# A two-layer attention and mixture-of-experts kernel: the three-part split of each group's row maxima moves from GpSimd to VectorE

## The chip, the cores and the metric

The kernel runs on one core of a Trainium2 chip, in one launch. The metric is the device time of one execution in microseconds (us), the median of several runs. Engines are called as the profile calls them: PE is TensorE (matmuls; PEld its weight loads), DVE is VectorE, ACT is ScalarE, POOL is GpSimd, SP is SyncE, which here only issues DMAs. A "q" behind a name (POOLq) is that engine's sequencer: waits, semaphore updates, DMA issues.

## What is computed

The input is 16 sequences (batches) of 512 tokens with 128 channels, float32. Two layers follow each other, each with a residual and layernorms around it. Cut to what matters:

```python
# layer 0: attention, 16 heads of 8 channels, rotary q and k, a relative-position bias
att = einsum('bhid,bhjd->bhij', q, k) + bias          # causal mask, scaled by 1/sqrt(8)
y = softmax(att) @ v ;  y @ Wp + bp
x = x + layernorm(attention0(layernorm(x)))
# layer 1: causal attention without bias, then a mixture of 8 experts, 2 per token
h = x1 + attention1(layernorm(x1))
h = h + moe(layernorm(h))                             # silu(h w1) * (h w2) @ w3, top-2 of 8
x = x + layernorm(h)
```

Softmax needs, for each query and head, a number near the maximum of its scores, which is subtracted before the exponential. This kernel finds that maximum exactly, on its own, before it computes the scores a second time for the exponential.

## The kernel before

**The work.** There are 32 attentions, one per batch b and layer l, written `(b, l)`. They follow each other as (0,0), (1,0), (0,1), (2,0), (1,1) and so on. Each has four groups g of four heads, so there are 128 groups. The queries and keys are split into three bfloat16 parts each, so that bfloat16 matmuls give float32 accuracy; the parts go out to DRAM (`q_bounce`, `k_bounce`) and come back stacked along the partitions (`q_stack`, `k_stack`).

**One group** goes through these steps:

- `max`, six pieces: PE computes scores with queries on the partitions (L1143; in layer 1 also the mask, L1149). DVE reads them from PSUM (the tensor `banks`) and leaves the maxima in `top`. In layer 0 it does so with one custom add-and-maximum per head and query tile and a reduction of the far keys (L1684, L1673), in layer 1 with one reduction per piece (L1667).
- `split_max`: the group's maxima, 128 partitions by 16 float32 numbers, are split into three bfloat16 parts in `m_parts`. These are four instructions one after the other, each waiting for the one before: round (L1536), take the rest (L1537), round the rest (L1538), take what is left (L1539). POOL does this step. Then the semaphore `m_split` is raised (L1540).
- `turn_max`: PE waits for `m_split` and transposes the parts (L1154), ACT copies them out of PSUM to `m_rows` (L1377), SP writes them by DMA into rows of `q_stack` (L1006). So the later matmul subtracts the maxima by itself.
- `exp`, six pieces: PE computes the scores with keys on the partitions (L1170, with bias and mask L1176, L1181, L1186), ACT takes the exponential (L1393) into `probs`.
- `values`: PE multiplies `probs` by the values (L1204), ACT copies the result (L1401).

The maxima of a group run two or three groups ahead of its exponentials, so the split, the transposition and the small DMA have that long.

**Beside the groups** run the steps between attentions and those of the experts. On POOL: the sums of the rotary halves (L1519) and the rests of the q and k split (L1522, L1525), the reciprocal roots of the layernorms (L1471, L1472), their application (L1476, four instructions per step) and additions (L1492, L1502, L1512), and the indirect DMAs that sort tokens to experts (`scatter`, L1553) and bring them back (`gather`, L1563). Each scatter first waits until the one before has landed. On DVE: the layernorm statistics (L1612 to L1619), rotary products (L1628, L1630), the scaling of the context (L1694, L1695), the ranking of tokens (L1716 to L1760), the product of the experts' halves (L1808, L1813), the weighted sum (L1821).

**What sets the order.** Every engine runs its steps in one fixed order that the program writes out. Python code makes the five orders before the kernel is built: `every_step` lists all steps in a wanted order, and `in_time` plays a schedule with a price for every step on every engine (`parts_of`) and its prerequisites (`needs`). Each engine takes, at every moment of that schedule, the ready step that stands first in the list, with one queue per kind of step. The schedule also gives out the seven PSUM banks that the PE steps share. On the chip an engine waits at a step whose input isn't there, and everything behind it on that engine waits too. In the list a group's `split_max` stands behind piece 0 of the next group's maxima, `turn_max` behind piece 2.

```python
"split_max": [("pool", 1.0, 0)],
"turn_max": [("pe", 0.25, 0), ("act", 0.35, 0), ("sp", 1.4, 2.0)],
"scatter": [("pool", 1.0, 2.6)],
```

The numbers are the modelled busy time in us and what passes after it until the result is there.

Of the kernel before, what the change touches and what calls it, by code (L numbers as in the profile page):

```python
# [255 lines left out]
def parts_of(step):  # L256
    kind, a = step[0], step[1:]
    if kind == "max":
        b, l, g, i = a
        tile, _, pairs = MAX_PIECES[i]  # L260
        pe = pairs * (0.11 + 0.05 * tile + 0.06 * l) + 0.05
        dve = (0.29, 0.48, 0.69, 0.82)[tile] * 2 * pairs if l == 0 else (0.7, 1.22, 0.95, 1.22)[tile]
        return [("pe", pe, 0), ("dve", dve, 0)]
    if kind == "exp":
        b, l, g, i = a
        tile, _, pairs = EXP_PIECES[i]
        pe = pairs * (0.11 + 0.035 * (3 - tile) + (0.39 if tile < 3 else 0.22) * (l == 0) + 0.06 * l) + 0.05
        return [("pe", pe, 0), ("act", (1.02, 0.81, 1.02, 0.6)[tile], 0)]
    if kind == "values":
        kt = a[3]  # L270
        return [("pe", (1.0, 0.79, 0.58, 0.38)[kt], 0)] + ([("act", 0.6, 0)] if kt == NT - 1 else [])
    if kind == "split":
        b, l, i, stage = a
        if stage == 0:
            return ([("pool", 1.3, 0)] if l == 0 else []) + [("act", 0.63, 0)]
        return [("pool", 1.17, 0), ("act", 0.63, 0)] if stage == 1 else [("pool", 1.17, 0), ("sp", 4.5, 4.0)]
    if kind == "stats":
        return [("dve", 1.5, 0), ("pool", 2.06 if a[1] == 2 else 1.03, 0)]
    if kind == "norm":
        return [("pool", 4.5 if a[1] in (1, 2, 5) else 3.2, 0)]  # L280
    if kind in ("project_k", "project_q"):
        return [("pe", 1.4, 0), ("dve", 1.5, 0)] if a[1] == 0 else [("pe", 0.7, 0), ("act", 0.6, 0)]
    return {
        "split_max": [("pool", 1.0, 0)],
        "turn_max": [("pe", 0.25, 0), ("act", 0.35, 0), ("sp", 1.4, 2.0)],
        "to_channels": [("pe", 1.1, 0), ("act", 0.78, 0)],
        "project_v": [("pe", 1.1, 0), ("act", 0.6, 0)],
        "context": [("pe", 1.6, 0), ("dve", 0.85, 0)],
        "context_back": [("pe", 0.6, 0), ("act", 0.6, 0)],
        "attended": [("pe", 1.1, 0), ("dve", 0.7, 0)],  # L290
        "gate": [("pe", 0.9, 0), ("dve", 2.6, 0), ("act", 0.2, 0)],
        "weigh": [("dve", 1.2, 0)],
        "rank": [("pe", 1.2, 0), ("dve", 0.4, 0)],
        "place": [("dve", 1.3, 0)],
        "plan": [("dve", 4.5, 0)],
        "turn_h": [("pe", 1.1, 0), ("act", 0.78, 0)],
        "up": [("pe", 1.15, 0), ("act", 0.4, 0)],
        "mul": [("dve", 0.86, 0)],
        "down": [("pe", 0.65, 0), ("act", 0.28, 0)],
        "fetch_w": [("sp", 0.6, 3.6)],  # L300
        "fetch_h": [("sp", 0.6, 4.0)],
        "put": [("sp", 0.5, 6.0)],
        "load": [("sp", 0.5, 4.5)],
        "band": [("sp", 50.0, 12.0)],
        "stack_in": [("sp", 1.8, 10.5)],
        "spill": [("sp", 0.5, 5.0)],
        "recall": [("sp", 0.9, 3.5)],
        "store": [("sp", 0.5, 4.0)],
        "clear": [("sp", 0.4, 4.0)],
        "scatter": [("pool", 1.0, 2.6)],  # L310
        "gather": [("pool", 1.0, 2.6)],
        "finish": [("dve", 2.9, 0)],
        "turn_bias": [("pe", 0.5, 0), ("act", 0.6, 0)],
        "split_bias": [("dve", 12.0, 0)],
        "consts": [("dve", 4.0, 0)],
        "blocks": [("sp", 4.0, 2.5)],
    }[kind]


def needs(step, engine, latest):  # L320
# [29 lines left out]
    elif kind == "turn_max":  # L350
# [1 line left out]
        before = [latest(step, "turn_max")]  # L352
        two = latest(before[0], "turn_max") if before[0] else None
        if engine == "pe":
            out.append((("split_max", b, l, g), "pool"))
        if engine == "act" and two:
            out.append((two, "sp"))
        if engine == "sp" and g == 0:
# [55 lines left out]
    elif kind == "max":  # L414
# [1 line left out]
        if engine == "pe" and g == 0 and i == 0:  # L416
            out += [(("stack_in", b, l), "sp"), (("blocks",), "sp")]
        if engine == "dve" and i == 0 and b >= 1:
            out.append((("split_max", b - 1, l, g), "pool"))
        if engine == "dve" and step == ("max", 0, 0, 0, 0):  # L420
            out.append((("turn_bias", H - 2), "act"))
    elif kind == "split_max":
# [273 lines left out]
def sandwich(nc, din, const, out):  # L696
    ctx = ExitStack()
    with ctx:
# [188 lines left out]
        def heads(b, g, i):  # L887

            return (GROUPS * b + g) * NT * GH + HEADS_MAXED[i + 1]
# [40 lines left out]
        with nc.Block() as block:  # L930
# [515 lines left out]
            def _(pool):  # L1446
# [78 lines left out]
                        nc.gpsimd.tensor_tensor(parts[:, 2, :], qk_rest[:, i, :], parts[:, 1, :],  # L1525
                                                ALU.subtract).then_inc(split_done[i], 1)

                def split_max(s, b, l, g):
                    pool.wait_ge(maxed[l], heads(b, g, PIECES - 1) if l == 0 else turn["max", b, 1, g, PIECES - 1])
                    if turn[s] > 2:  # L1530

                        pool.wait_ge(m_turned, turn[s] - 2)
                    by_head = m_parts[:, g % 2, :, :, :, :].rearrange("p e i r t -> p t r e i")
                    whole = top[l][:, g, :, :].rearrange("p t (r e) -> p t r e", e=2)
                    rest = m_rest[:, :, :].rearrange("p t (r e) -> p t r e", e=2)
                    step(nc.gpsimd.tensor_copy(by_head[:, :, :, :, 0], whole))  # L1536
                    step(nc.gpsimd.tensor_tensor(rest, whole, by_head[:, :, :, :, 0], ALU.subtract))  # L1537
                    step(nc.gpsimd.tensor_copy(by_head[:, :, :, :, 1], rest))  # L1538
                    step(nc.gpsimd.tensor_tensor(by_head[:, :, :, :, 2], rest, by_head[:, :, :, :, 1], ALU.subtract))  # L1539
                    pool.engine_nop().then_inc(m_split, 1)  # L1540

                def scatter(s, b, i):
                    pool.wait_ge(placed, b + 1)
                    if i == 0 and b in (SETS[0][0], SETS[1][0]):
# [18 lines left out]
                    nc.gpsimd.indirect_dma_start(y_rows[:, i // NT, i % NT, :], None,  # L1563
                                                 y_sorted[SET_OF[b] % 2], bass.IndirectOffsetOnAxis(ap=rows_y[:, b, i:i + 1], axis=0)).then_inc(gathered, 16)

                parts = {"stats": stats, "norm": norm, "split": split, "split_max": split_max, "scatter": scatter, "gather": gather}
                for s in orders["pool"]:
                    parts[s[0]](s, *s[1:])

# [1 line left out]
            def _(dve):  # L1571
# [80 lines left out]
                def max_piece(s, slot, b, l, g, n):  # L1652
                    tile, pair0, pairs = MAX_PIECES[n]
                    keys = P * (tile + 1)
                    count = 2 * pairs
                    h0 = GH * g + 2 * pair0
                    dve.wait_ge(max_scores[l], turn[s])
                    if n == 0 and b >= 1:
                        dve.wait_ge(m_split, turn["split_max", b - 1, l, g])
                    scores = slot[:, :, 0:keys * pairs].rearrange("p e (r k) -> p e r k", r=pairs)  # L1660
                    if pairs == 1:
                        scores = scores[:, :, 0, :]
                    if l == 1:
                        dst = top[1][:, g, tile, 2 * pair0:2 * pair0 + count].rearrange("p (r e) -> p e r", e=2)
                        if pairs == 1:
                            dst = dst[:, :, 0]
                        nc.vector.tensor_reduce(dst, scores, AX_X, ALU.max).then_inc(maxed[1], 1)  # L1667
                        return
                    if b == 0 and g == 0 and n == 0:
                        dve.wait_ge(bias_copied, H // 2)  # L1670
                    if tile >= 2:
                        fars[0] += 1
                        nc.vector.tensor_reduce(far_max[:, tile - 2, h0:h0 + count], scores[:, :, 0:keys - NEAR], AX_X,  # L1673
                                                ALU.max).then_inc(far_maxed, 1)
                        dve.wait_ge(far_maxed, fars[0])
                    near = min(NEAR, keys)
                    for r in range(pairs):
                        for e in range(2):
                            j = 2 * (pair0 + r) + e
                            h = GH * g + j  # L1680
                            if nears[0] >= NBUF:
                                dve.wait_ge(maxed[0], nears[0] - NBUF + 1)
                            least = far_max[:, tile - 2, h:h + 1] if tile >= 2 else 2.0 * MASKED
                            nc.vector.tensor_tensor_reduce(  # L1684
                                out=near_sum[:, nears[0] % NBUF, 0:near], in0=slot[:, e, keys * (r + 1) - near:keys * (r + 1)],
                                in1=bias_qk[:, h, NEAR - near:NEAR], scale=1.0, scalar=least, op0=ALU.add, op1=ALU.max,
                                accum_out=top[0][:, g, tile, j:j + 1]).then_inc(maxed[0], 1)
                            nears[0] += 1

                def context(s, slot, b, l, k):  # L1690
                    dve.wait_ge(ctx_turned, turn[s])
# [124 lines left out]
                def finish(s, b):  # L1816
                    dve.wait_ge(gathered, 16 * 2 * NT * (b + 1))
                    dve.wait_ge(recalled, 32 * (b + 1))
                    for k in range(2):
                        for t in range(NT):  # L1820
# [4 lines left out]

                parts = {"consts": consts, "split_bias": split_bias, "stats": stats, "project_k": project_k, "project_q": project_q,
                         "max": max_piece, "context": context, "attended": attended, "gate": gate, "weigh": weigh,
                         "rank": rank, "place": put_in_place, "plan": plan, "mul": mul, "finish": finish}
                band_out()
                for s in orders["dve"]:  # L1830
                    parts[s[0]](s, *([slot_of(s)] if s in banked else []), *s[1:])
# [45 lines left out]
```

## Time and profile before

| what | value |
|---|---|
| median of 3 runs | 2237.05 us (2236.91 to 2243.55) |
| the profiled execution: its time | 2241.83 us |
| its span, first to last instruction | 2240.0 us |
| PE busy | 1712.1 us (76% of the span) |
| DVE busy | 1409.5 us (63%), 4745 instructions |
| ACT busy | 1053.5 us (47%) |
| POOL busy | 1046.8 us (47%), 1469 instructions |
| mean granted PE clock, share of full speed | 0.895 |

The first 230 us hold the setup and the first attentions, the last 340 us the end of the attentions and the last experts; in between (230 to 1900 us, 113 of the 128 groups) the pattern repeats. "Busy" counts only the instructions that work on data. "Idle before" an instruction is time in which its engine had nothing running, with the instruction or DMA whose end released it. A wait that is put down to "POOLq L1540" ended when POOL raised `m_split`.

### The profile page before, as it was taken

Reading aid. Unit: us, or ns where it says so; the run is one execution under the profiler, and the core shown is the slowest. Engines: PE = TensorE matmul, PEld = TensorE weight load, DVE = VectorE, ACT = ScalarE, POOL = GpSimd, SP = SyncE. Lnnn points to the kernel's source line nnn. Section 1 sums busy time; section 2 is a strip of 40 time slices with the busy share of each in tenths; the row PEclk is TensorE's granted clock in tenths of the full one; section 3 lists DMA queues with packets and bytes.
Section 4 is the critical chain, followed back from the end, with each engine's and each line's share of the span. In section 5 each row is a group of like instructions: output and inputs, shape, how many; then the busy total and the mean of one; then the engine's idle time right before and its main releaser. Section 6 shows DMA issues by size and latency. Waiting matters only on the chain. (4 is left out here: it accounts for less than half of the span.)

```text
span 2240.0 us, 61021 instructions
## 1 busy us (share of the span) xinstructions
PE 1712.1 (76%) x22737; PEld 1086.8 (49%) x22737; DVE 1409.5 (63%) x4745; ACT 1053.5 (47%) x1721; POOL 1046.8 (47%) x1469
## 2 busy tenths in 40 slices
PE   1368687978877988878798978889877968868513
PEld 0135354544454655545454645555554736545413
DVE  1654777777657666856767685767667666547322
ACT  0136355564545555535455554545545544535201
POOL 3405435363615353453646464463626453556532
PEclk9579799998989989989899999989998989989757
DMA  8942433533254445455544535455544545374433
GB/s 157 244 116 56 108 74 63 108 79 90 80 124 109 102 103 121 100 121 125 124 115 114 122 101 142 101 130 122 120 115 117 147 119 129 105 199 134 149 101 108
DMA packets 215621, 262.90 MB, mean 117 GB/s; under 512 B 29544, under 2 KB 173833, under 8 KB 209185
## 3 DMA queue, kind: packets, MB, share of 16 engines
q1 hardware_dynamic: 203500, 240.25, 44.6%
q0 software_dynamic: 8192, 16.79, 2.7%
q8 instruction: 183, 3.00, 0.6%
q10 hardware_dynamic: 3636, 1.96, 0.3%
q14 instruction: 110, 0.89, 0.1%
HBM read 157.93 MB, written 98.63 MB: 115 GB/s over the span
## 5 line engine op out<-in xcount | busy, mean ns | idle before, releaser
L1393 ACT ACTIVATE probs<-banks 128x1024 f32<-128x1024 f32 (+2 forms) x768 | 664.0, 880 | 475.2 <-PE banks L1181 270.4
L1667 DVE TENSOR_REDUCE top<-banks 128x2 f32<-128x768 f32 (+3 forms) x384 | 393.0, 1042 | 159.0 <-PE banks L1149 156.1
L1143 PE MATMUL banks<-k_stack,q_stack 60*128 60x384 bf16 (+3 forms) x2048 | 295.3, 320 | 126.7 <-DMA q_stack<-q_bounce 59.9
L1204 PE MATMUL single<-probs,v_aug 128*32 128x512 f32 (+3 forms) x4096 | 387.8, 468 | 5.0 <-ACT probs L1393 4.3
L1170 PE MATMUL banks<-q_stack,k_stack 63*128 63x512 bf16 (+3 forms) x2048 | 309.8, 313 | 74.4 <-ACT probs L1393 23.5
L1536 POOL CAST m_parts<-top 128x16 bf16<-128x16 f32 x128 | 32.9, 257 | 577.5 <-DVE top L1667 319.8
L1260 PE MATMUL banks<-hT_tile,wbuf 128*128 128x128 f32 x1416 | 214.4, 300 | 31.6 <-issue 21.2
L1684 DVE CUSTOM_DVE_ANT_0 near_sum<-banks,bias_qk,far_max 128x256 f32<-128x256 f32 x512 | 227.6, 482 | 9.1
L1553 POOL DMA_INDIRECT h_sorted<-normed,rows_u x128 | 131.4, 1027 | 198.0 <-DMA h_sorted<-normed,rows_u 131.2
L1260 PEld LDWEIGHTS banks<-hT_tile,wbuf 128*128 128x128 f32 x1416 | 186.5, 206 | 59.8 <-issue 39.2
L1673 DVE TENSOR_REDUCE far_max<-banks 128x2 f32<-128x256 f32 (+1 forms) x256 | 141.6, 553 | 108.5 <-PE banks L1143 107.8
L1143 PEld LDWEIGHTS banks<-k_stack,q_stack 60*128 60x128 bf16 x2048 | 95.0, 96 | 235.2 <-issue 113.4
L1170 PEld LDWEIGHTS banks<-q_stack,k_stack 63*128 63x128 bf16 x2048 | 101.1, 94 | 212.1 <-issue 95.5
L1176 PE MATMUL banks<-bias_two,pieces_bf 64*128 64x144 bf16 (+4 forms) x4096 | 201.9, 218 | 0.2 <-issue 0.2
L1684 DVE CUSTOM_DVE_ANT_0 near_sum<-banks,bias_qk 128x128 f32<-128x128 f32 (+1 forms) x512 | 150.8, 353 | 62.6 <-PE banks L1143 61.0
L1563 POOL DMA_INDIRECT y_rows<-y_sorted,rows_y x128 | 124.4, 972 | 123.3 <-issue 83.5
L1176 PEld LDWEIGHTS banks<-bias_two,pieces_bf 64*128 64x128 bf16 x4096 | 159.5, 95 | 30.9 <-issue 4.1
L1808 DVE SCALAR_TENSOR_TENSOR gated<-gated,banks 128x256 f32<-128x256 f32 x177 | 73.9, 418 | 142.2 <-ACT gated L1427 141.7
L1181 PE MATMUL banks<-bias_last,pieces_bf 64*128 64x176 bf16 (+2 forms) x2048 | 154.9, 230 | 0.0
L1204 PEld LDWEIGHTS single<-probs,v_aug 128*32 128x32 f32 x4096 | 90.7, 111 | 99.3 <-issue 36.8
L1427 ACT ACTIVATE gated<-banks 128x256 f32<-128x256 f32 x177 | 67.8, 383 | 143.3 <-PE banks L1260 140.6
L1269 PE MATMUL banks<-wbuf,hidden 128*128 128x128 f32 x708 | 129.4, 309 | 7.4 <-DVE hidden L1813 5.6
(157 smaller groups left out, 2960.2 us busy)
## 6 DMA issues: line engine op xcount, KB each, us to landing
wbuf<-in_expert_weights SPq DMA_DIRECT2D x177, 384.0 KB
k_stack<-k_bounce SPq DMA_DIRECT2D x64, 384.0 KB, 7.9
q_stack<-q_bounce SPq DMA_DIRECT2D x64, 384.0 KB, 9.3
k_bounce<-k_parts SPq DMA_DIRECT2D x64, 192.0 KB
q_bounce<-q_parts SPq DMA_DIRECT2D x64, 192.0 KB
h_sorted<-y_tiles SPq DMA_DIRECT2D x48, 256.0 KB, 3.8
h_tiles<-h_sorted SPq DMA_DIRECT2D x177, 64.0 KB
y_sorted<-y_tiles SPq DMA_DIRECT2D x39, 256.0 KB, 4.1
```

Of the source, the lines that this page charges most:

```text
L1143: ins = mm(slot[:, e, keys * pr:keys * (pr + 1)], q_stack[p][rows(e, FIXED), pair, P * tile:P * tile + P], k_stack[p][rows(e, FIXED), pair ...
L1170: ins = mm(slot[:, e, at:at + queries], k_stack[p][rows(e), pair, P * tile:P * tile + P], q_stack[p][rows(e), pair, P * tile:T], start=Tru ...
L1176: mm(slot[:, e, at + first:at + last], eye32(e, a), bias_two[rows(e, 64), pair, 0:last - first], start=False, stop=False)
L1181: ins = mm(slot[:, e, at + first:at + last], eye64(e, a), bias_last[rows(e, 64), pair, 0:last - first], start=False, stop=(a == 1))
L1204: ins = mm(single[32 * j:32 * j + 2 * VCOL, P * kt:T], v_flat[WHEN[b, l] % 2][:, at:at + 2 * VCOL], probs[:, prob_index(b, l, g, kt) % PBU ...
L1260: ins = mm(slot[:, 0, TILE * j:TILE * j + TILE], wbuf[:, i % WBUF, P * j:P * j + P], hT_tile[:, chunk % 2, TILE * (n % CHUNK):TILE * (n % ...
L1269: ins = mm(slot[:, 0, 0:C], hidden[:, i % HBUF, j, :], wbuf[:, i % WBUF, col:col + C], start=(j == 0), stop=(j == HALVES - 1))
L1393: nc.scalar.activation(dst, src, ACT.Exp, scale=SCALE).then_inc(exp_done, 1)
L1553: nc.gpsimd.indirect_dma_start(h_sorted[k % 2].rearrange("i p c -> (i p) c"), bass.IndirectOffsetOnAxis(ap=rows_u[:, b % 2, i:i + 1], axis=0),
L1667: nc.vector.tensor_reduce(dst, scores, AX_X, ALU.max).then_inc(maxed[1], 1)
L1673: nc.vector.tensor_reduce(far_max[:, tile - 2, h0:h0 + count], scores[:, :, 0:keys - NEAR], AX_X, ALU.max).then_inc(far_maxed, 1)
L1684: nc.vector.tensor_tensor_reduce(out=near_sum[:, nears[0] % NBUF, 0:near], in0=slot[:, e, keys * (r + 1) - near:keys * (r + 1)], in1=bias_ ...
```

## The change

The step `split_max` moves from the POOL program to the DVE program, with the same four operations on the same tensors, the same two waits ahead of them and the same semaphore behind them. In the planner its price changes from 1.0 us on POOL to 0.9 us on DVE, and the three places that name the engine of `split_max` as a prerequisite follow. Since the orders are made from these prices, the orders of all engines are made anew.

```diff
-        "split_max": [("pool", 1.0, 0)],
+        "split_max": [("dve", 0.9, 0)],
...
         if engine == "pe":
-            out.append((("split_max", b, l, g), "pool"))
+            out.append((("split_max", b, l, g), "dve"))
...
         if engine == "dve" and i == 0 and b >= 1:
-            out.append((("split_max", b - 1, l, g), "pool"))
+            out.append((("split_max", b - 1, l, g), "dve"))
...
-                def split_max(s, b, l, g):
-                    pool.wait_ge(maxed[l], heads(b, g, PIECES - 1) if l == 0 else turn["max", b, 1, g, PIECES - 1])
-                    if turn[s] > 2:
-
-                        pool.wait_ge(m_turned, turn[s] - 2)
-                    by_head = m_parts[:, g % 2, :, :, :, :].rearrange("p e i r t -> p t r e i")
-                    whole = top[l][:, g, :, :].rearrange("p t (r e) -> p t r e", e=2)
-                    rest = m_rest[:, :, :].rearrange("p t (r e) -> p t r e", e=2)
-                    step(nc.gpsimd.tensor_copy(by_head[:, :, :, :, 0], whole))
-                    step(nc.gpsimd.tensor_tensor(rest, whole, by_head[:, :, :, :, 0], ALU.subtract))
-                    step(nc.gpsimd.tensor_copy(by_head[:, :, :, :, 1], rest))
-                    step(nc.gpsimd.tensor_tensor(by_head[:, :, :, :, 2], rest, by_head[:, :, :, :, 1], ALU.subtract))
-                    pool.engine_nop().then_inc(m_split, 1)
...
+                def split_max(s, b, l, g):
+                    dve.wait_ge(maxed[l], heads(b, g, PIECES - 1) if l == 0 else turn["max", b, 1, g, PIECES - 1])
+                    if turn[s] > 2:
+
+                        dve.wait_ge(m_turned, turn[s] - 2)
...
+                    step(nc.vector.tensor_copy(by_head[:, :, :, :, 0], whole))
+                    step(nc.vector.tensor_tensor(rest, whole, by_head[:, :, :, :, 0], ALU.subtract))
+                    step(nc.vector.tensor_copy(by_head[:, :, :, :, 1], rest))
+                    step(nc.vector.tensor_tensor(by_head[:, :, :, :, 2], rest, by_head[:, :, :, :, 1], ALU.subtract))
+                    dve.engine_nop().then_inc(m_split, 1)
```

## Rows read from the trace of the kernel before

**Rows 1.** Busy time per engine from 230 to 1900 us.

```profile
core 0: us, PE busy (x) PEld busy (x) DVE busy (x) ACT busy (x) POOL busy (x), PEclk, DMA share, GB/s
230.00:1900.00 1670.00, 1401.20 (x19163) 870.53 (x19165) 1159.39 (x3895) 873.74 (x1399) 800.92 (x1170) 0.92 0.47 111
```

**Rows 2.** PE's waits, 230 to 1900 us: total us, times, longest us.

```profile
PE banks L1154 <- POOLq L1540: 75.4, 32, 12.0
PE banks L1143 <- DMA q_stack<-q_bounce: 51.2, 13, 14.9
PE banks L1143 <- DVE top L1684: 24.1, 31, 4.9
...
PE banks L1095 <- POOL normed L1476: 16.9, 8, 3.6
...
PE banks L1252 <- DMA h_tiles<-h_sorted: 13.1, 2, 7.4
PE banks L1170 <- DVE top L1684: 12.0, 23, 1.8
PE banks L1170 <- DVE top L1667: 7.7, 12, 3.3
```

**Rows 3.** POOL's waits, 230 to 1900 us.

```profile
POOL m_parts L1536 <- DVE top L1667: 309.9, 44, 15.2
POOL m_parts L1536 <- DVE top L1684: 168.0, 21, 14.1
POOL h_sorted L1553 <- DMA h_sorted<-normed,rows_u: 104.3, 37, 11.0
```

**Rows 4.** Timeline of POOL around 1800 us: start, length in us, instruction.

```profile
1795.17 1.01 POOL L1553 DMA_INDIRECT h_sorted<-normed,rows_u  x1 [9.79 <-DMA h_sorted<-normed,rows_u]
...
1810.51 0.96 POOL L1553 DMA_INDIRECT h_sorted<-normed,rows_u  x1 [2.03 <-DMA h_sorted<-normed,rows_u]
1811.47 0.26 POOL L1536 CAST m_parts<-top 128x16 bf16<-128x16 f32 x1
...
1812.43 0.27 POOL L1539 TENSOR_TENSOR m_parts<-m_rest,m_parts 128x16 bf16<-128x16 f32 x1
```

**Rows 5.** Timeline of DVE and of PE around the same time.

```profile
1795.05 1.22 DVE L1667 TENSOR_REDUCE top<-banks 128x2 f32<-128x1024 f32 x1 [0.71 <-PE banks L1149]
...
1800.74 0.22 PE L1186 MATMUL banks<-pieces_bf 64*128 64x64 bf16 x4
1812.92 0.27 PE L1154 MATMUL banks<-eye_bf,m_parts 128*48 128x128 bf16 x1 [11.96 <-POOLq L1540]
```

**Rows 6.** SP's waits, 230 to 1900 us.

```profile
SPq L1006 <- ACT m_rows L1377: 280.2, 67, 15.0
```

**Rows 7.** DVE instruction groups, whole span: count, busy us, mean ns, idle before.

```profile
L1752 DVE TENSOR_TENSOR row_picked<-pick,row_of 128x32 f32<-128x32 f32 x32 | 4.6, 183 | 0.0
L1733 DVE TENSOR_TENSOR taken<-pick 128x32 bf16<-128x32 f32 x16 | 3.1, 195 | 0.6
L1726 DVE CAST top_ids_f<-top_ids 128x8 f32<-128x8 uint32 x16 | 2.7, 171 | 0.6
L1738 DVE TENSOR_TENSOR top_p<-top_p,gap_exp 128x4 f32<-128x4 f32 x16 | 2.6, 162 | 0.5
```

**Rows 8.** One DVE and one POOL instruction at 687.5 us, from the timeline.

```profile
687.50 1.31 DVE L1748 TENSOR_TENSOR row_of<-earlier,small 128x32 f32<-128x32 f32 x1
687.49 1.28 POOL L1492 TENSOR_TENSOR x<-x 128x512 f32<-128x512 f32 x1
```

**Rows 9.** The same DVE line and L1821 by tile: ns min/median/max.

```profile
L1748 DVE TENSOR_TENSOR row_of<-earlier,begin x9: 189/191/403, 456.5 to 1903.7; 128x32 f32<-128x32 f32 x9
L1821 DVE SCALAR_TENSOR_TENSOR result<-y_rows,top_p,result x128: 338/346/3201, 981.4 to 2228.4; 128x128 f32<-128x128 f32 x128
```

**Rows 10.** POOL instruction groups, whole span: count, busy us, mean ns, idle before.

```profile
L1476 POOL TENSOR_SCALAR normed<-x,mean_var,rstd 128x128 f32<-128x128 f32 x128 | 106.6, 839 | 3.0
L1519 POOL TENSOR_TENSOR qk_f<-qk_f,qk_rest 128x512 f32<-128x512 f32 x32 | 40.6, 1269 | 96.6 <-DVE qk_rest L1630 96.3
L1525 POOL TENSOR_TENSOR q_parts<-qk_rest,q_parts 128x512 bf16<-128x512 f32 x32 | 37.2, 1163 | 10.0 <-ACT q_parts L1370 9.5
L1492 POOL TENSOR_TENSOR x<-x 128x512 f32<-128x512 f32 x16 | 20.3, 1269 | 1.3
```

More of the change, by code:

```diff
@@ L1564, in gather @@
                                                  y_sorted[SET_OF[b] % 2], bass.IndirectOffsetOnAxis(ap=rows_y[:, b, i:i + 1], axis=0)).then_inc(gathered, 16)
-                parts = {"stats": stats, "norm": norm, "split": split, "split_max": split_max, "scatter": scatter, "gather": gather}
+                parts = {"stats": stats, "norm": norm, "split": split, "scatter": scatter, "gather": gather}
                 for s in orders["pool"]:
@@ L1688, in max_piece @@
                             nears[0] += 1
+                def split_max(s, b, l, g):
+                    dve.wait_ge(maxed[l], heads(b, g, PIECES - 1) if l == 0 else turn["max", b, 1, g, PIECES - 1])
+                    if turn[s] > 2:
+                        dve.wait_ge(m_turned, turn[s] - 2)
+                    by_head = m_parts[:, g % 2, :, :, :, :].rearrange("p e i r t -> p t r e i")
+                    whole = top[l][:, g, :, :].rearrange("p t (r e) -> p t r e", e=2)
+                    rest = m_rest[:, :, :].rearrange("p t (r e) -> p t r e", e=2)
+                    step(nc.vector.tensor_copy(by_head[:, :, :, :, 0], whole))
[3 more added lines that the diff above has]
+                    dve.engine_nop().then_inc(m_split, 1)
                 def context(s, slot, b, l, k):
@@ L1827, in _ @@
                          "max": max_piece, "context": context, "attended": attended, "gate": gate, "weigh": weigh,
-                         "rank": rank, "place": put_in_place, "plan": plan, "mul": mul, "finish": finish}
+                         "rank": rank, "place": put_in_place, "plan": plan, "mul": mul, "finish": finish, "split_max": split_max}
                 band_out()
```

## The prediction

> **What bounds the kernel now.** I read the stretch from 230 to 1900 us first, because it holds 113 of the 128 groups and repeats. There PE is busy for 1401 of 1670 us, DVE for 1159, ACT and POOL for about half the time [rows 1]. No engine is full. PE is the nearest to it, and its 269 us of idle time are what a better arrangement can win. So the next view is what PE waited for. The first row is the one that the change is about: 75.4 us in 32 waits at the transposition of the maxima, each ended by POOL raising `m_split` [rows 2]. That is 28% of PE's idle time, at an instruction that PE needs for nothing urgent: the maxima run two or three groups ahead. It costs because PE's order is fixed and the work behind it waits too.
>
> Why is POOL late? The view of POOL's own waits has two halves. In 65 of the 113 groups POOL stood at the split with nothing to do until DVE had the last maximum, 309.9 + 168.0 us in all [rows 3]; there the split begins at once. In the other 48 it was busy or blocked with another step. The longest case shows how. DVE finished the group's last maximum at 1796.3 us [rows 5]. POOL was in a series of scatters, each waiting for the landing of the one before, and came to the split at 1811.5 us, 15 us late [rows 4]. PE had run dry at 1801.0 and stood for 11.96 us [rows 5]. The scatters' waits take 104.3 us of POOL in this stretch [rows 3], and the planner priced them shorter than that. POOL is a queue in which steps with waits on DMAs stand ahead of a step that PE needs.
>
> **What the change removes.** Four POOL instructions, from 1811.47 to 1812.70 us, so 1.23 us a group [rows 4], 128 x 1.23 = 157 us of POOL's time, and their place behind POOL's other work. DVE found the maxima, so by the time that it reaches the split the input is there. The added wait on `maxed` is for DVE's own last instruction, the one on `m_turned` for a transposition two groups back, which PE has long done: neither holds up what is queued behind it by more than the end of an instruction. Of the 75.4 us I take 70 as gone. The 5 that stay are for those groups in which DVE itself comes to the split late. Bounds: nothing (if PE stands at the same place for DVE) and 75.4.
>
> **What it adds.** Four small dependent instructions on DVE in each group. No row shows this form (128x16, float32 to bfloat16, strided), so I take the nearest: two casts near 171 ns (L1726), two subtractions between 183 and 195 ns (L1752, L1733), and 0.5 us over 16 instructions, 0.03 us, as the pause of a dependent one (L1738) [rows 7]. That is 2 x 0.17 + 2 x 0.19 + 4 x 0.035 = 0.86 us.
>
> To this comes a collision that the trace shows elsewhere. A DVE subtraction of this size that takes 191 ns as a rule took 1.31 us when it began 0.01 us after a POOL addition of 1.28 us: it ended with it [rows 8, 9]. The weighted sum on DVE has a median of 346 ns and a longest case of 3201 [rows 9]. POOL's two-input instructions of 512 columns are eight groups: one like L1519, four like L1525, three like L1492, together 40.6 + 4 x 37.2 + 3 x 20.3 = 250 us, 11% of the span [rows 10]. A split that begins in one waits 0.6 us on average; one that begins during the 0.9 us of a split (208 of them in 2240 us, so 8%) can hold the next DVE instruction for 1.2 us. 0.11 x 0.6 + 0.08 x 1.2 = 0.16 us, say 0.2. So 1.06 us a group, 128 x 1.06 = 136 us of DVE's time, with 110 (no collision) and 250 (about 2 us a split, colliding with L1476 too) as the ends.
>
> How much of that reaches PE? DVE is idle for 31% of the stretch [rows 1], so a delay of 1.06 us is worn off after about 1.06 / 0.31 = 3.4 us. PE waits for DVE's maxima 31 + 23 + 12 = 66 times, 43.8 us [rows 2], once in 25 us. If only those waits grow: 113 x 3.4/25 x about 0.6 us = 9 us. If every split is passed on whole: 113 x 1.06 = 120 us. I take 26. It lies near the lower end, because of DVE's idle time, and above it, because waits that today just don't occur will, and because the end of a group is where DVE has work in hand. Work that stands behind the split on DVE are the next group's pieces (they hold PSUM banks that PE wants), the expert products and the statistics for POOL; their cover is the same 31%.
>
> **What is late next.** PE without those waits runs earlier into things that come at their own pace: the stacks from DRAM (51.2 us), the layernormed tokens (16.9), the sorted tokens (13.1) [rows 2], together 81 of 269 us, 30%. I let them take back 30% of the 70 us, 21 us. The other ends are nothing and all of it.
>
> **The sum**, against the profiled execution of 2241.8 us: - 70 + 26 + 21 = - 23 us, 2219 us. That execution lies 4.8 us above the median shown, so on the scale of the median 2237 - 23 = 2214. Edits priced at nothing: the planner's `needs`, which only say who does it; the SP order, since the small DMA is the same. SP stands for `m_rows` for 280 us [rows 6], so an earlier transposition lets other DMAs out sooner. I count that in the range.
>
> **Rivals.**
>
> - *DVE becomes what PE waits for* (slower, 0.23). Place: the split sits between the last maximum of one group and the first of the next, while both banks and PE wait for DVE. Price: 113 times the delay that PE sees. The point from which it decides: 70 - 21 = 49 us, so 0.43 us a group. With 0.6 us a group it is 68 us, net + 19, 2256 us. For it: the 66 waits for DVE exist already, and DVE goes from 63% to 69% busy. Against: PE's waits for it are short today (43.8 us in 66). The collision is its sharpest form. POOL's layernorm steps are four instructions of about 0.8 us in a row (L1476) [rows 10]; if each of the four DVE instructions had to sit out one of them, a split would take 3 us and not 1. Here stands a rule of the Trainium skill, "SBUF — State Buffer", section "Who interferes with whom": a VectorE instruction with two SBUF inputs and a GpSimd instruction that reads SBUF exclude each other for the whole instruction, and copies and casts can do the same in a two-port mode. By that rule, the trace agrees at 687.5 us; that it also holds for L1476 no row above settles.
> - *Nothing measurable* (0.15). The order is made anew with the split as one more DVE step, placed in the list behind piece 0 of the next group. If DVE takes that piece first, and a statistics or expert step too, the split is again 1 to 3 us late; 32 waits of 2.4 us at L1154 stay, now ended by DVE. Then 2237 us, give or take 7. Against: the plan knows DVE's steps well, they have no DMA in them, while POOL was late through landings. The case in which the change doesn't do what it says would look the same.
> - *POOL's relief counts too* (faster, 0.14, beyond the forecast). 478 us of standing at the split end on POOL [rows 3], and steps queued behind come sooner; if half of the 81 us of stack, layernorm and token waits go instead of taking 21 back: - 70 + 26 - 40 = - 84 at most, half of that likelier, about 2185 us.
>
> **The numbers.** Forecast (2195 to 2230) 0.48, relief 0.14, nothing 0.15, slower 0.23. A measurement of this kernel can tell 0.3%, 7 us, from no change: faster 0.62, same 0.15, slower 0.23. The time is that of the forecast, 2214. For eight in ten the range goes from 2180 (most of the relief) to 2256 (the slower rival at 0.6 us a group). Where it ends faster, its own range is 2185 to 2230.
>
> **What would show it.** Right: the waits at the transposition fall from 75 to under 15 us in the middle stretch; POOL's busy time falls by some 129 us (four instructions near 0.25 us) and its standing for `top` is gone; DVE has 512 more instructions of 0.17 to 0.2 us, few of them above 0.5; PE's waits for `top` grow from 44 to about 70 us. Wrong: these grow beyond 95 us; or the waits at L1154 stay with DVE as the releaser; or DVE's four instructions average over 0.4 us; or the waits for the stacks swell by more than 40 us, so that the transfers and not POOL's queue set the pace.

## The result and the profile after

The changed kernel is slower: 2271.66 us (2265.55 to 2277.41) against 2240.3 for the kernel before in the same comparison, a ratio of 1.0137 (95% interval 1.01 to 1.0174), so 31 us more. The forecast was 2214 us, faster, with a range to 2256. It missed the sign and the range. The rival that ends slower was right in direction; the measured time lies beyond the 2256 us that it gave.

The stretch from 230 to 1900 us of the kernel after, to hold against [rows 1]:

```profile
230.00:1900.00 1670.00, 1400.36 (x18795) 854.88 (x18797) 1247.74 (x4280) 863.01 (x1375) 676.44 (x706) 0.92 0.46 109
```

POOL has lost 124 us of work there, DVE has gained 88, and PE is as busy as before, but with 18795 matmuls in place of 19163: it gets less far in the same time. What PE waited for in that stretch, to hold against [rows 2] (`top` now comes from L1670 in layer 0 and L1653 in layer 1):

```profile
PE banks L1143 <- DMA q_stack<-q_bounce: 51.8, 13, 8.9
PE banks L1170 <- ACT probs L1393: 45.2, 54, 7.2
PE banks L1143 <- DVE top L1670: 37.6, 38, 12.6
PE banks L1170 <- DVE top L1670: 20.6, 28, 4.2
...
PE banks L1170 <- DVE top L1653: 12.3, 14, 4.7
PE banks L1143 <- DVE top L1653: 9.8, 14, 2.9
PE banks L1154 <- DVEq L1688: 8.2, 10, 3.0
```

The first row of before, 75.4 us at the transposition, is down to 8.2. That part went as forecast. In its place stand PE's waits for DVE's maxima, 80 us where the same four kinds made 48 (three of them in [rows 2], 3.8 us in the fourth), and its waits for ACT's exponentials at L1170, 45.2 us, which before were:

```profile
PE banks L1170 <- ACT probs L1393: 18.6, 25, 2.7
```

These weren't in the forecast at all. The split itself, by line, whole span:

```profile
L1684 DVE CAST m_parts<-top 128x16 bf16<-128x16 f32 x128 | 34.7, 271 | 2.6
L1687 DVE TENSOR_TENSOR m_parts<-m_rest,m_parts 128x16 bf16<-128x16 f32 x128 | 30.9, 242 | 4.4
L1686 DVE CAST m_parts<-m_rest 128x16 bf16<-128x16 f32 x128 | 27.7, 216 | 4.4
L1685 DVE TENSOR_TENSOR m_rest<-top,m_parts 128x16 f32<-128x16 f32 x128 | 24.9, 195 | 4.4
```

118 us of work and 16 of pauses are 134 us, 1.05 us a group. The forecast had 1.06. So the cost on DVE itself was right and the total was not. So were the signs: every one that the prediction names as right came (8.2 us at the transposition, POOL's busy time down by 128 us, 512 more DVE instructions, PE's waits in the three kinds that it counted from 43.8 to 70.5 us), and none that it names as wrong. They tell that the instructions do what I priced; none of them looks at the orders. What the change does elsewhere had to be found by runs.

One more thing is in the sums. PE's busy time rose from 1712.1 to 1735.2 us for the same 22737 matmuls, while the mean granted clock fell from 0.895 to 0.888. Of the 36 us by which the span grew, 23 are PE taking longer and 12 are PE standing still (540 us in place of 528).

### The profile page after: what moved, and what is told of

The parts are those of the page before. It is cut to its first block and busy times, and to the rows that moved or that the text cites. A ratio compares the mean times of both kernels' runs of the same rounds, so it can differ in the third digit from the quotient of the medians.

```text
span 2275.6 us, 61058 instructions
## 1 busy us (share of the span) xinstructions
PE 1735.2 (76%) x22737; PEld 1087.5 (48%) x22737; DVE 1529.7 (67%) x5257; ACT 1056.2 (46%) x1721; POOL 918.8 (40%) x957
## 5 line engine op out<-in xcount | busy, mean ns | idle before, releaser
L1653 DVE TENSOR_REDUCE top<-banks 128x2 f32<-128x768 f32 (+3 forms) x384 | 394.0, 1043 | 155.1 <-PE banks L1149 149.4
L1170 PE MATMUL banks<-q_stack,k_stack 63*128 63x512 bf16 (+3 forms) x2048 | 313.1, 315 | 127.5 <-ACT probs L1393 51.2
L1204 PE MATMUL single<-probs,v_aug 128*32 128x512 f32 (+3 forms) x4096 | 396.6, 473 | 6.5 <-ACT probs L1393 4.4
L1472 POOL TENSOR_TENSOR rstd<-var_eps,minus_half 128x4 f32<-128x4 f32 x80 | 83.1, 1039 | 515.5 <-DVE var_eps L1605 513.5
L1539 POOL DMA_INDIRECT h_sorted<-normed,rows_u x128 | 129.8, 1014 | 280.4 <-DMA h_sorted<-normed,rows_u 174.5
L1670 DVE CUSTOM_DVE_ANT_0 near_sum<-banks,bias_qk,far_max 128x256 f32<-128x256 f32 x512 | 227.7, 482 | 9.0
L1170 PEld LDWEIGHTS banks<-q_stack,k_stack 63*128 63x128 bf16 x2048 | 101.9, 95 | 259.6 <-issue 93.6
L1549 POOL DMA_INDIRECT y_rows<-y_sorted,rows_y x128 | 124.1, 970 | 118.7 <-issue 78.8
L1670 DVE CUSTOM_DVE_ANT_0 near_sum<-banks,bias_qk 128x128 f32<-128x128 f32 (+1 forms) x512 | 152.0, 354 | 22.8 <-PE banks L1143 15.6
L1476 POOL TENSOR_SCALAR u<-x,mean_var,rstd 128x128 f32<-128x128 f32 x64 | 50.0, 788 | 211.4 <-DVE u L1711 211.4
```

The lines of the kernel that those rows point to most:

```text
L1170: ins = mm(slot[:, e, at:at + queries], k_stack[p][rows(e), pair, P * tile:P * tile + P], q_stack[p][rows(e), pair, P * tile:T], start=Tru ...
L1204: ins = mm(single[32 * j:32 * j + 2 * VCOL, P * kt:T], v_flat[WHEN[b, l] % 2][:, at:at + 2 * VCOL], probs[:, prob_index(b, l, g, kt) % PBU ...
L1539: nc.gpsimd.indirect_dma_start(h_sorted[k % 2].rearrange("i p c -> (i p) c"), bass.IndirectOffsetOnAxis(ap=rows_u[:, b % 2, i:i + 1], axis=0),
L1670: nc.vector.tensor_tensor_reduce(out=near_sum[:, nears[0] % NBUF, 0:near], in0=slot[:, e, keys * (r + 1) - near:keys * (r + 1)], in1=bias_ ...
```

## The experiments

Each of the twelve was run side by side with the kernel before; its ratio and interval are from that comparison, and the differences in us are that ratio on 2240 us. Two theories stood at first. **Theory 1:** DVE's added load costs. **Theory 2:** the move is good and the orders that the planner made anew are bad. A third asked whether any new plan scatters the time by a per cent.

**1. The move without the new orders.** The planner gets the old price and engine. The splits are then taken from POOL's order and put behind the last maximum on DVE.

```diff
         orders, banked, _ = in_time(steps)
+        orders["pool"] = [s for s in orders["pool"] if s[0] != "split_max"]
+        orders["dve"] = [s for step in orders["dve"] for s in
+                         ([step, ("split_max", *step[1:4])] if step[0] == "max" and step[4] == PIECES - 1 else [step])]
```

> The split runs on DVE, but the orders of PE, ACT, SP and the banks are those of the kernel before, POOL's is that less the splits, and DVE's is that with each split right behind the group's last maximum. Theory 1 (DVE's load is what costs: every microsecond it carries more reaches PE): about as slow as the change, 2260 to 2285 us. Theory 2 (the orders that the planner made anew are what costs, and the move alone is good): faster than before, 2205 to 2230 us, with under 15 us of waits at the transposition in the middle stretch.

Measured: 2256.17 us, ratio 1.0069 (1.0043 to 1.0096), 15 us slower than before. Neither theory had it: the move alone loses, and loses about half of what the change does.

**2. The new orders without the move.** The split is POOL's code; its place in POOL's order is by its start in the plan made with the DVE price.

```diff
+        begun = {(s, e): ended[s, e] - busy - more for s in steps for e, busy, more in parts_of(s)}
+        moved = [s for s in orders["dve"] if s[0] == "split_max"]
+        orders["dve"] = [s for s in orders["dve"] if s[0] != "split_max"]
+        orders["pool"] = sorted(orders["pool"] + moved, key=lambda s: begun[s, "dve" if s[0] == "split_max" else "pool"])
```

> The split stays on POOL, but all orders are those that the planner makes with the DVE price; the splits stand in POOL's order where the plan has them in time. Theory 1: near the kernel before, 2230 to 2250 us, since DVE has no more to do than then. Theory 2: slow, 2270 to 2310 us, since the new orders cost and POOL's queue still makes the splits late.

Measured: 2310.23 us, 1.0304 (1.0273 to 1.0336). PE's waits, whole span:

```profile
PE banks L1158 <- POOLq L1544: 96.6, 38, 12.4
...
PE banks L1174 <- ACT probs L1397: 52.6, 68, 3.9
```

The second row (L1174 is L1170 here) is the mark of the new orders. It stood at 23.5 us in the profile of before, is 29.3 in experiment 1 and 51.2 in the change. It comes with the order, whichever engine splits. (Experiment 8 has 35.7 us there without being slower, so the row is a mark and not a price.) With the split on DVE these same orders are 1.7% faster, 37 us (1.0304 against 1.0137). There is the queue relief that I forecast, and more. But this comparison is unfair to POOL, because the plan didn't have the splits on it.

**3 and 4. Only a price.** The kernel before with 1.2 in place of 1.0 for the split on POOL, and the change with 1.1 in place of 0.9 for DVE.

```diff
-        "split_max": [("pool", 1.0, 0)],
+        "split_max": [("pool", 1.2, 0)],
```

> The kernel before with one number changed: the planner's price of a split on POOL is 1.2 us in place of 1.0 (1.23 us is what it takes). No instruction changes, only the orders. Theory 3 (a plan made anew falls anywhere within a per cent or so, whatever the reason): off from before by more than 7 us, to either side. Theories 1 and 2 as stated say nothing of it; if it is within 7 us, a new plan by itself is no explanation.

> The change with the planner's price of a split on DVE 1.1 us in place of 0.9 (measured: mean 1.03, median 0.92). Only the orders change. Theory 1: as slow as the change, 2260 to 2285 us. Theory 3: off from the change by more than 7 us to either side.

Measured: 2237.78 us, 0.9989 (0.9963 to 1.0015), and 2283.81, 1.0181 (1.0149 to 1.0213). One new plan is as good as the old one. Experiment 4 lies in theory 1's range and 10 us above the change (by the ratios, give or take 11), so it doesn't decide on theory 3. Both plans made for a split on DVE (that of the change, which experiment 2 uses too, and that of experiment 4) are slow, and neither plan made for POOL (experiment 3, and experiment 8 below) is. Two against two speak against mere chance in the plan; they don't exclude it.

What the planner itself says can be had from its code without a chip, and I hadn't asked for it before the forecast. The schedule that `in_time` plays ends at 2270.1 us for the kernel before, 2277.6 for experiment 3, 2303.6 for the change and 2313.7 for experiment 4. So the planner has the change 33.5 us slower and experiment 4 43.6 us, where 31 and 41 were measured. It has no clock and no collisions in it, and it doesn't say how much is load and how much order. For experiment 8, where the price of a scatter in the model itself is raised, it has + 32 us, and the chip showed no change.

**5. The load alone.** The kernel before with the four instructions also on DVE, into tiles that nobody reads.

```diff
+        orders["dve"] = [s for step in orders["dve"] for s in
+                         ([step, ("extra", *step[1:4])] if step[0] == "max" and step[4] == PIECES - 1 else [step])]
...
+                def extra(s, b, l, g):
+                    dve.wait_ge(maxed[l], heads(b, g, PIECES - 1) if l == 0 else turn["max", b, 1, g, PIECES - 1])
+                    by_head = x_parts[:, g % 2, :, :, :, :].rearrange("p e i r t -> p t r e i")
...
```

> The kernel before, orders and all, with the splits on POOL as they were; behind each group's last maximum DVE also does the same four instructions into tiles that nobody reads. So DVE has the load of the change and PE's waits for POOL stay. Theory A (the load on DVE costs some 60 us, of which the waits for POOL that went gave 45 back, hence the 15 us more of the split on DVE under the old orders): 2285 to 2315 us, with 100 us or more of PE's waits for DVE's maxima in the middle stretch. Theory B (the load costs about 15 us, and the waits for POOL that went were worth nothing, since other waits took their place): 2250 to 2265 us.

Measured: 2266.61 us, 1.0114 (1.0088 to 1.0139): 26 us, near where theory B ends and far below A. With experiment 1 this gives the account under the old orders: the load costs 26, and leaving POOL's queue gives back about 10 (2 to 18, by the two intervals), so 15 remain. The stretch from 230 to 1900 us here still has 59.1 us of waits at the transposition and 79 us for maxima.

**6 and 7. Which groups.** Each group's split goes by one of two engines, each with its own semaphore and tile for the rest. First the 40 groups in which POOL came over 1 us after the last maximum (read one by one from the timeline of before), then the other 88.

```diff
+        on_dve = {(1, 0, 3), (2, 0, 0), (3, 0, 0), ...}
+        orders["pool"] = [s for s in orders["pool"] if s[0] != "split_max" or s[1:] not in on_dve]
...
-                    pe.wait_ge(m_split, turn["split_max", b, l, g])
+                    pe.wait_ge(splits[split_by[b, l, g][0]], split_by[b, l, g][1])
```

> Old orders; only the 40 groups in whose profile POOL came over 1 us late to the split are split by DVE, the other 88 stay on POOL (each engine with its own semaphore and its own tile for the rest). Theory A: most of the 75 us of waits at the transposition go for a third of the load: 60 x 40/128 = 19 us lost, 45 won, 2205 to 2225 us. Theory B: 2240 to 2255 us, no gain.

> The complement: DVE splits the 88 groups in which POOL was on time, POOL the 40 in which it was late. Old orders. Theory A: two thirds of the load without the gain, 60 x 88/128 = 41 us: 2270 to 2290 us. Theory B: 2245 to 2258 us.

Measured: 2235.33 us, 0.9971 (0.9947 to 0.9995), a gain of 6, and 2284.74, 1.0183 (1.0155 to 1.0211), a loss of 41. The first lies between the ranges of the two theories, the second in that of A. The direction is as theory A had it: where POOL is late the move pays, where it is on time it costs. The second loss is larger than that of the load on all 128 groups by itself, and the two don't add up to experiment 1 (+ 35 against + 15). I have no cause for that surplus. Its profile has the lowest granted clock of the old-order runs, 0.877, and PE's idle time is no longer than in experiment 5 (541 us both): the difference is PE's busy time, 1748 us against 1723. Some 13 us of the surplus are there at the 28th group, whose copy starts at 512.5 us. In experiment 1 it starts at 499.4, with five more splits on DVE by then.

**8. Are the scatters' landings what makes POOL late?** One price: 4.5 us in place of 2.6.

```diff
-        "scatter": [("pool", 1.0, 2.6)],
+        "scatter": [("pool", 1.0, 4.5)],
```

> The kernel before with one price of the planner changed: a scatter's landing 4.5 us in place of 2.6, so that other POOL steps are planned between scatters. No instruction changes. If POOL is late at the splits because scatters land later than the plan has it, the 75 us of waits at the transposition shrink to under 40 and the time is 2215 to 2235 us. If it is late through the sheer number of its steps, the waits stay and the time is within 10 us of before.

Measured: 2241.1 us, 1.0007 (0.9988 to 1.0025), no change, though the waits at the transposition in the middle stretch fell from 75.4 to 43.5 us. Its copies of finished groups by ACT, first and last start (before: 2067.4 for the last), and its longest kind of PE wait, whole span:

```profile
L1401 ACT ACTIVATE ctxT<-single x128: 577/597/631, 142.9 to 2044.4; 128x512 f32<-128x512 f32 x128
```

```profile
PE banks L1095 <- POOL normed L1476: 80.2, 12, 39.6
```

The last group is done 23 us earlier than before. Then the end of the kernel stands 39.6 us for one layernorm that POOL does late, at 2090 us. So with 32 us less of waits the groups were done 23 us sooner, and the new plan gave most of it back at the end (the profiled execution's span is 2232.5 us). Neither half of the expectation holds whole: the waits shrank, but to 43.5 and not under 40, and the time is not 2215 to 2235 us but that of before. Scatters are part of why POOL is late. What the wait is worth by itself this run can't tell, since every order was made anew with it: in experiment 3 the same waits are 49.4 us, 26 less than before, and the last group is done only 10 us sooner.

**Where the time goes, by stage.** ACT's copy of each finished group tells how far a kernel is. This view restricted to the start gives the 28th copy, over the whole span the 128th. The first pair is the kernel before, then experiment 1, then experiment 5 (first and last start in us):

```profile
L1401 ACT ACTIVATE ctxT<-single x28: 589/597/605, 142.9 to 485.5; 128x512 f32<-128x512 f32 x28
L1401 ACT ACTIVATE ctxT<-single x128: 578/597/632, 142.9 to 2067.4; 128x512 f32<-128x512 f32 x128
```

```profile
L1404 ACT ACTIVATE ctxT<-single x28: 590/597/603, 140.4 to 499.4; 128x512 f32<-128x512 f32 x28
L1404 ACT ACTIVATE ctxT<-single x128: 581/597/628, 140.4 to 2079.0; 128x512 f32<-128x512 f32 x128
```

```profile
L1404 ACT ACTIVATE ctxT<-single x28: 590/597/604, 142.3 to 498.5; 128x512 f32<-128x512 f32 x28
L1404 ACT ACTIVATE ctxT<-single x128: 579/597/628, 142.3 to 2089.7; 128x512 f32<-128x512 f32 x128
```

Experiment 1 is 14 us behind after the first 28 groups and 12 behind after all 128: the loss seems to fall into a fifth of the groups. With the load alone it is 13 and then 22, in the change 18 and then 34. These are single executions: in experiment 10 below, which does these 28 groups exactly as before, the 28th copy starts at 480.8 us and not at 485.5. The place of the loss is therefore tested by runs (9 to 12). In that first stage DVE has more to do per group. From 230 to 500 us it is busy 205 of 270 us (76%), from 800 to 1300 us it is 345 of 500 (69%):

```profile
230.00:500.00 270.00, 226.18 (x3356) 126.56 (x3358) 204.88 (x691) 149.81 (x217) 125.81 (x203) 0.93 0.39 83
...
800.00:1300.00 500.00, 427.23 (x5712) 271.51 (x5712) 345.04 (x1164) 263.89 (x430) 245.34 (x350) 0.93 0.47 113
```

Of the six stretches of 270 us from 230 us on it is the one with the most DVE work; the others have 66 to 72%. That made a new pair of theories, C and D.

**9 and 10. The same load early or in the middle.** Experiment 5 with two doses behind each of 28 groups.

```diff
-                         ([step, ("extra", *step[1:4])] if step[0] == "max" and step[4] == PIECES - 1 else [step])]
+                         ([step] + 2 * [("extra", *step[1:4])] if step[0] == "max" and step[4] == PIECES - 1
+                          and 0 <= WHEN[step[1], step[2]] < 7 else [step])]
```

> The kernel before with unread work on DVE, twice the four instructions behind each of the first 28 groups (the attentions up to about 490 us), some 55 us of DVE time in all. Theory C (a microsecond on DVE costs by the stretch: before the experts start, DVE is 76% busy with little idle time to hide it, and the group loop waits for it): half or more reaches the end, 2263 to 2280 us. Theory D (it costs the same everywhere, 25 us for the 128 doses of the load alone, so 0.2 us each): 56 doses, 11 us, 2248 to 2256 us.

> The same doubled work behind 28 groups in the middle (the 15th to the 21st attention, about 850 to 1300 us). Theory C: under 10 us, 2240 to 2250 us, since the same execution with the load everywhere lost nothing there. Theory D: 11 us, 2248 to 2256 us. If both this and the early one cost over 15 us, DVE's load costs more than in proportion to its dose.

Measured: early 2293.25 us, 1.0237 (1.0211 to 1.0264), in the middle 2255.88, 1.0075 (1.0051 to 1.0099). The same 56 doses cost 53 us early and 17 in the middle. Early nearly every microsecond on DVE (57 more by the 28th group) is one for the kernel. C has the order of the two right and both sizes too low (2280 and 2250 were its ends); the middle one lies at D's upper end, the early one refutes D. Both cost over 15 us, which I had named as the sign that DVE's load costs more than in proportion to its dose. Early it shows in the traces: one dose cost 13 us by the 28th group, two cost 44 (485.5 to 529.7), though the profiled execution of the early load is the fastest of its six (2278 us). The first 28 groups of before, of experiment 1, of experiment 5 and of the early load:

```profile
0.00:485.50 485.50, 328.80 (x4604) 185.01 (x4604) 292.15 (x1031) 209.80 (x306) 202.91 (x296) 0.88 0.50 109
```

```profile
0.00:499.40 499.40, 336.13 (x4606) 185.94 (x4608) 325.09 (x1151) 210.43 (x307) 172.93 (x176) 0.86 0.49 106
```

```profile
0.00:498.50 498.50, 339.45 (x4604) 187.28 (x4604) 321.95 (x1150) 210.93 (x307) 203.43 (x296) 0.86 0.49 107
```

```profile
0.00:529.70 529.70, 350.49 (x4606) 192.23 (x4608) 349.24 (x1257) 211.65 (x306) 204.17 (x296) 0.84 0.46 100
```

The matmuls are the same, so the extra time can be parted. Of the 44 us of the early load PE stands for 22 and is busy for 22 longer, at a granted clock of 0.84 for 0.88. Of the 13 of experiment 5, 11 are PE being busy longer, of the 14 of experiment 1, 7. So about half or more of what this stage loses isn't PE waiting but PE running slower. Whether the stage is dear because DVE has little room there, as theory C says, or also because PE's clock falls there more easily, these runs don't part.

**11 and 12. Choosing by stage.** Experiment 6 with only the 35 late groups after the first 28, and a split on DVE for all 100 groups after the first 28. The edit is the set `on_dve` alone.

> Old orders; DVE splits only 35 of the 40 groups in which POOL was late, those after the first 28 groups, POOL the rest. Theory C: the 9 us that the version with all 40 lost in the first 490 us are not lost, its 10 us of gain later stay: 2225 to 2234 us, faster than both kernels. Theory D: as that version, 2232 to 2238 us.

> Old orders; DVE splits every group but the first 28, which POOL splits. Theory C (the 15 us that the split on DVE costs under the old orders are lost in the first 490 us, and later load and relief cancel): 2232 to 2246 us. Theory D (each of the 100 splits costs the same 0.12 us as in the whole): 12 us lost, 2249 to 2256 us.

Measured: 2227.18 us, 0.9934 (0.9909 to 0.9958), and 2239.53, 1.0004 (0.999 to 1.0019). Both times as theory C had them. Taking 28 groups of 128 back from DVE wins all of the 15 us that the move cost under the old orders. And the first of them is faster than both kernels, by 9 to 20 us against before: it moves the split only where POOL is late, outside the first stage. Why it beats experiment 6 (8 us by the ratios) is less clear. Theory C has the gain in the first 490 us, but there the two profiles agree: the 28th copy starts at 491.7 us here and at 492.4 in experiment 6, and they part later (2054.4 and 2066.4 us for the last). Both, like experiments 7 and 12, have the first copy at 147 to 150 us in place of 142.9; what these four versions with two semaphores lose in the setup I haven't looked into. Its waits, whole span, where before had 35.2 and 79.8 us:

```profile
PE banks L1153 <- DVE top L1694: 42.6, 49, 5.8
...
PE banks L1164 <- POOLq L1550: 26.8, 16, 12.2
```

## Why the prediction was wrong

**What bounds the kernel:** that PE stands for POOL at the transposition, and that scatters hold POOL up there, was read rightly [rows 2 to 5]. What the reading left out is that the kernel has a first stage with another limit. I took 230 to 1900 us as one repeating stretch. Its first sixth is the part where DVE has 76% and not 66 to 72%, and there the move costs most.

**What the change removes:** forecast 70 us, 49 after what comes next. The waits went (75.4 to 8.2), but for the end they gave about 10 us under the old orders (experiment 5 less experiment 1). This is the first and larger term that failed. I priced the relief and the load apart, and they meet at the same engine. In experiments 8 and 3, with no load added, the last group was done 23 us sooner with 32 us less of these waits, and 10 us sooner with 26 less. In experiment 1 PE, let go by POOL, ran into DVE, which had just been given the work: its waits for the L1684 and L1667 maxima over the whole span are 68 us in the kernel before, 108 with the load alone and 138 with the load and without the waits for POOL.

**What it adds:** 1.06 us a group forecast, 1.05 measured, with the collision in it. That it came out to a hundredth is luck: the instructions and pauses without collisions are 0.94 us by the medians where I had 0.86, the collisions 0.11 where I had 0.2. The median of a split is below the mean because a few are held for long. The longest, around 1597 us of the kernel after, on DVE and on POOL:

```profile
1597.18 2.75 DVE L1684 CAST m_parts<-top 128x16 bf16<-128x16 f32 x1
```

```profile
1596.45 1.11 POOL L1539 DMA_INDIRECT h_sorted<-normed,rows_u  x1 [0.18 <-issue]
1597.59 1.17 POOL L1522 TENSOR_TENSOR qk_rest<-qk_f,k_parts 128x512 f32<-128x512 f32 x1
1598.70 1.16 POOL L1522 TENSOR_TENSOR qk_rest<-qk_f,q_parts 128x512 f32<-128x512 f32 x1
```

A cast of 0.2 us begins during a scatter of POOL and ends with the second of the two POOL instructions behind it. By the rule of the Trainium skill, "SBUF — State Buffer", section "Who interferes with whom", that a cast can exclude GpSimd too, the trace agrees in kind. Only 8 of the 512 instructions took over 0.45 us, and each of them began while POOL had one running and ended within 0.1 us of the end of one of POOL's; three, this one among them, sat out two or three of POOL's in a row. A scatter or gather as a rule holds nothing: the 24 casts that began in one (L1539, L1549) have medians of 206 and 203 ns, with a few that ended with it. And what the prediction left open, whether the collision holds for L1476 too, is settled: 46 of the 512 began during one, and the longest took 0.42 us with 0.68 us of the POOL instruction still to come. One such, on DVE and on POOL:

```profile
1376.57 0.42 DVE L1687 TENSOR_TENSOR m_parts<-m_rest,m_parts 128x16 bf16<-128x16 f32 x1
```

```profile
1375.67 1.58 POOL L1476 TENSOR_SCALAR u<-x,mean_var,rstd 128x128 f32<-128x128 f32 x2
```

It ends at 1376.99 us, in the middle of the second of the two POOL instructions. Such instructions are slowed (0.42 us where the median is 0.23), not shut out, so for L1476 the rule that the prediction tells doesn't hold here.

**How much reaches PE:** forecast 26 us. The load alone cost 26 us, so the total was hit, but not by its working: I spread it evenly over PE's waits, and it is half early, and there mostly PE's busy time. PE's waits for maxima over the middle stretch grew by 33 us (48 to 80), or by 27 in the three kinds that I had counted, as forecast.

**What is late next:** forecast 21 us, taken back by the waits for the stacks, the layernormed and the sorted tokens. These waits didn't move (81.2 us before and after). What took time back were the maxima and, in the change, ACT at L1170 (18.6 to 45.2 us).

**Edits priced at nothing:** here the second failure lies. I named the planner's change as one of `needs` alone and gave new orders a place only in a rival, as a way to no difference. Experiment 1 and the change differ in the orders alone (ratios 1.0069 and 1.0137), so the new orders cost 15 of the 31 us (5 to 25, by the two intervals), with the waits for ACT at L1170 as their mark. The planner's schedule, 33.5 us longer, was there to be read before any run. Which steps of the new order do it stays open. PE's busy time, too, I took as fixed, and it grew by 23 us.

**The sum by the runs:** load 26, relief - 10, new orders + 15: 31 us. Forecast: 26, - 49 (- 70 + 21), 0. Of the 54 us between the two sums, 39 are the relief and 15 the orders.

**The rivals:** "DVE becomes what PE waits for" had the sign. Its place (before both banks and PE) fits mainly early, and its sharpest form, four instructions each sitting out a POOL step, didn't happen: the four average 0.2 to 0.27 us. "Nothing measurable" had the new order in it but looked for its cost at L1154, where DVE held PE for 8.2 us in ten waits. "POOL's relief counts too" found nothing: POOL standing for DVE moved to other steps, 379.1 us at L1472 in the same stretch (57.7 before), where the split's 478 had been. Its 2185 us doesn't follow from its own sum either: half of 84 us is 42, about 2195.

## What to carry to other kernels

A wait that is bought off with work on another engine isn't worth what it is worth alone, if that engine is the next one waited for: here some 70 us of waits gave 10. Price the added work by stage: here each microsecond on DVE came back nearly whole in the first stage and a third of it in the middle, and moving work only for the instances that are late, outside that stage, can turn a loss into a gain. When a program plans its own order, a price handed to another engine is an edit of every queue; ask the plan how long it has become, and test the move with the orders held, and the orders without the move.

## What the runs showed of the hardware

The granted clock takes part in such differences. In the change 23 of 36 us are PE being busy longer with the same matmuls, at a mean clock of 0.888 for 0.895; in the run with 88 groups on DVE it is 36 of 50 us at 0.877. In these two runs the busy time grew by 1.8 and 2.7 times what the idle time did. It is no fixed ratio: with the load alone it is 11 us busy and 13 idle, in experiment 1 9 and 6, both at an unchanged mean clock of 0.895, and in experiment 12 PE is busy 9 us longer and stands 17 us less. A sum over idle times alone misses that part.
